# The maxima of an attention kernel reach the shift row of q by small transfers instead of through TensorE

## The chip, the cores and the metric

One core of a Trainium2 chip runs the whole kernel. The metric is the time of one execution on the device in microseconds (us); lower is better. TensorE multiplies matrices, VectorE, ScalarE and GpSimd compute elementwise and reduce, SyncE (SP) issues transfers and waits. Memory on the chip is SBUF (128 partitions) and PSUM, into which TensorE writes.

## The reference

Masked attention of 512 targets over 512 neighbours, with 8 heads of 16 numbers each, an output projection, a residual and a layer norm:

```
msg = h_neigh[None] + E[edge_types]              # edge_types = adj, 0 or 1
q = (x @ Wq.T + bq).reshape(512, 8, 16)
k = (msg @ Wk.T + bk).reshape(512, 512, 8, 16)
v = (msg @ Wv.T + bv).reshape(512, 512, 8, 16)
scores = einsum('bhd,bnhd->bhn', q, k) / 4
mask = adj[:, None, :] == 0
attn = softmax(where(mask, -1e9, scores)); attn = where(mask, 0, attn)
out = einsum('bhn,bnhd->bhd', attn, v).reshape(512, 128) @ Wo.T + bo
result = layernorm(x + out)
```

Only pairs with adj = 1 count, so k and v are needed with E[1] alone. Each row of targets needs the maximum of its unmasked scores, head by head, before the exponential.

## The kernel before

**Tiling.** The work is cut into 8 macros: macro m is the target tile m // 2 (128 targets) with the four heads of group q = m % 2. Each of a macro's four heads g has its own strip of 32 partitions: 16 numbers of the head and 16 spare rows. In k_sb the spare rows hold -1, in q_sb they hold 0.

**Stages of a macro.** `units(m, heads)` multiplies q by k with targets on the partitions, one PSUM bank `ps_u[g]` for each head. `unit_max(m, g)` on VectorE adds the mask and takes the maximum over the neighbours, one number for each target, into a column of `peak`. `turn_peaks(m)` on TensorE turns these columns into rows, four matmuls by an identity into bank `ps_u[3]`; `shift(m)` on VectorE adds them to q and writes `qs`, so that row 16 of each strip holds the maximum. `scores(m, heads)` multiplies again, with neighbours on the partitions, by `qs`: the row of -1 in k subtracts the maximum. `exp(m, g)` on ScalarE reads one of three banks `ps_s`; `mask_probs(m, g)` on GpSimd multiplies by the adjacency for most heads, and for the others `mask_scores` on TensorE adds a mask ahead of the scores. `values(m)` on TensorE multiplies by v, with a column of ones for the sum, and `copy_o(m)` moves the result out of PSUM. The end turns, normalises, projects, adds the residual, and takes the layer norm in three parts.

**Order.** Each engine's instructions are written out by hand and run in that order, with semaphores between engines. TensorE's loop turn p (from 2 to 7) is: units(p, [0, 1]), scores(p-2, [2, 3]), turn_peaks(p-1), values(p-3, [0, 1]), mask_scores(p-1, [0]), units(p, [2, 3]), scores(p-1, [0, 1]), values(p-3, [2, 3]). Before the loop stand units and turn_peaks of macro 0, units of macro 1, scores(0, [0, 1]) and the projection of v (line 576), whose copy by ScalarE (line 297) lets GpSimd make `v_ones` (line 219) and then mask. VectorE takes the four maxima of a macro in turn, with shift(m-1) after the first.

A score bank is free for (m, g) when the exponential three places before it is done, so scores(m, [0, 1]) also wait for exp(m-1, 2).

**Queues.** SP issues nine loads in a row at the start (adjacency, its transpose, x and bo among them) and then only waits for the results, which it stores. ScalarE's queue carries four more loads. `peak` has two slots of 128 columns, of which four are used.

Of the kernel before, what the change touches and what calls it, by code (L numbers as in the profile page):

```python
# [17 lines left out]
DH = D // H  # L18
NT = BN // P
QUAD = 4  # L20
STRIP = P // QUAD
MACROS = 2 * BT // P
# [27 lines left out]
def by_pool(m, g):  # L50
    return g in POOL_HEADS[m]
# [6 lines left out]
def attention_kernel(nc, kin, qin, vin, x, bv, bo, adj, adj_t, out):  # L58
    with ExitStack() as ctx:
        def sb(name, shape, dt=F32):  # L60
            return ctx.enter_context(nc.sbuf_tensor(name, shape, dt))
# [4 lines left out]
        def sem(name):  # L66
            return ctx.enter_context(nc.semaphore(name))
# [16 lines left out]
        msg = sb("msg", [P, BN])  # L84
        k_sb = sb("k_sb", [P, 2, BN])
        q_sb = sb("q_sb", [P, 2, BT])
        qs = sb("qs", [P, MACROS, P])
        minus = sb("minus", [P, 1])
        k_less = sb("k_less", [P, 2])
        k_bias = sb("k_bias", [P, 2])  # L90
# [4 lines left out]
        zeros = sb("zeros", [P, BN], BF16)  # L95
        one = sb("one", [P, 1])
        masked = sb("masked", [P, QUAD, BN], BF16)
        peak = sb("peak", [P, 2, P])
        probs = sb("probs", [P, MACROS, QUAD, NT, P])
        o_sb = sb("o_sb", [P, MACROS, P])  # L100
        r_denom = sb("r_denom", [P, MACROS, QUAD])
# [24 lines left out]
        mask0_ready, mask_ready, mask_t_ready = sem("mask0_ready"), sem("mask_ready"), sem("mask_t_ready")  # L126
        unit_scored = [sem(f"unit_scored{g}") for g in range(QUAD)]
        unit_maxed = [sem(f"unit_maxed{g}") for g in range(QUAD)]
        peak_turned, shifted = sem("peak_turned"), sem("shifted")
        scored = [sem(f"scored{g}") for g in range(QUAD)]  # L130
        exped, pool_masked = sem("exped"), sem("pool_masked")
# [14 lines left out]
        def strip(g):  # L146
            return slice(STRIP * g, STRIP * (g + 1))
# [4 lines left out]
        def tile(i):  # L152
            return slice(P * i, P * (i + 1))
# [1 line left out]
        def score_bank(m, g):  # L155
            return ps_u[g] if m == LASTM else ps_s[(QUAD * m + g) % 3]

        def turned_peaks(m, pair):

            return ps_u[3 if m < LASTM else 2 * pair][:, 0:P]  # L160

        def sum_of(m):
            return ps_s[0][:, 0:P] if m == LASTM - 1 else o_sum
# [14 lines left out]
        @block.sync  # L178
        def _(sp):
            sp.dma_start(qin_sb[:, 0:QX + P], qin[:, 0:QX + P]).then_inc(qin_in[0], 16)  # L180
            adj_v = adj.rearrange("(i p) n -> p i n", p=P)
            adj_t_v = adj_t.rearrange("(t p) b -> p t b", p=P)

            def load_adj(i):
                sp.dma_start(adj_sb[:, i, :], adj_v[:, i, :]).then_inc(adj_in[i], 16)

            def load_adj_t(half):
                bs = slice(2 * P * half, 2 * P * (half + 1))
                sp.dma_start(adj_t_sb[:, :, bs], adj_t_v[:, :, bs]).then_inc(adj_t_in[half], 16)

            load_adj(0)
            sp.dma_start(vin_sb[:], vin).then_inc(vin_in, 16)
            load_adj_t(0)
            load_adj(1)
            load_adj(2)
            load_adj_t(1)
            load_adj(3)
            sp.dma_start(x_sb[:], x.rearrange("(i p) d -> p i d", p=P)).then_inc(x_in, 16)
            sp.dma_start(bo_sb[:], bo.partition_broadcast(P)).then_inc(bo_in, 16)

            out_v = out.rearrange("(i p) d -> p i d", p=P)
# [128 lines left out]
        def _(dve):  # L330
# [4 lines left out]
            nc.vector.memset(peak[:], 0.0).then_inc(peak_zeroed, 1)  # L335
# [25 lines left out]
            def unit_max(m, g):  # L361
                if m % 2 == 0 and g == 0:
                    if m == 0:
                        dve.wait_ge(mask0_ready, 1)
                        dve.wait_ge(peak_zeroed, 1)
                    else:
                        dve.wait_ge(mask_ready, m // 2)
                dve.wait_ge(unit_scored[g], m + 1)
                if m:
                    dve.wait_ge(unit_maxed[g], m)  # L370
                at = STRIP * g + DH
                nc.vector.tensor_tensor_reduce(masked[:, g, :], ps_u[g][:], mask_max[:, m // 2, :], 1.0, FLOOR,  # L372
                                               ALU.add, ALU.max, peak[:, m % 2, at:at + 1]).then_inc(unit_maxed[g], 1)

            def shift(m):
                dve.wait_ge(q_act, 1 + m % 2 if m < 2 else 3 + m % 2)
                dve.wait_ge(peak_turned, m + 1)
                nc.vector.tensor_tensor(qs[:, m, :], turned_peaks(m, 0), q_sb[:, m % 2, tile(m // 2)],  # L378
                                        ALU.add).then_inc(shifted, 1)

            def shift_last(pair):
                dve.wait_ge(peak_turned, LASTM + 1 + pair)
                rows = slice(2 * STRIP * pair, 2 * STRIP * (pair + 1))
                nc.vector.tensor_tensor(qs[rows, LASTM, :], turned_peaks(LASTM, pair)[rows, :],
                                        q_sb[rows, LASTM % 2, tile(LASTM // 2)], ALU.add).then_inc(shifted, 1)

            for m in range(MACROS):
                unit_max(m, 0)
                if m:
                    shift(m - 1)  # L390
                unit_max(m, 1)
                unit_max(m, 2)
                if m == LASTM:
                    shift_last(0)
                unit_max(m, 3)
# [70 lines left out]
        def _(pe):  # L466
# [23 lines left out]
            def turn_peaks(m, heads=range(QUAD)):  # L490
                for g in heads:
                    pe.wait_ge(unit_maxed[g], m + 1)
                if m < LASTM:
                    pe.wait_ge(unit_maxed[3], m + 1)
                for g in heads:
                    last = nc.tensor.matmul(turned_peaks(m, heads[0] // 2)[strip(g), :], peak[:, m % 2, strip(g)],  # L496
                                            ident32[:], start=True, stop=True)
                last.then_inc(peak_turned, 1)

            def bank_free(m, g):  # L500
                sn = QUAD * m + g
                if m == LASTM:
                    pe.wait_ge(unit_maxed[g], MACROS)
                    pe.wait_ge(shifted, MACROS + g // 2)
                elif sn >= 3:
                    pe.wait_ge(exped, sn - 2)

# [6 lines left out]

            def scores(m, heads):
                q = m % 2
                pe.wait_ge(shifted, m + 1 + (m == LASTM))
                for g in heads:
                    if by_pool(m, g):
                        bank_free(m, g)  # L520
                for t in range(NT):
                    for g in heads:
                        last = nc.tensor.matmul(score_bank(m, g)[:, tile(t)], k_sb[strip(g), q, tile(t)],  # L523
                                                qs[strip(g), m, :], start=by_pool(m, g), stop=True,
                                                skip_group_check=True)
                        if t == NT - 1:
                            last.then_inc(scored[g], 1)
# [50 lines left out]
            for p in range(2, MACROS):  # L578
                units(p, [0, 1])
                if p == 2:  # L580
                    pe.wait_ge(v_copied, 1)
                scores(p - 2, [2, 3])
                turn_peaks(p - 1)
                if p == 3:
                    pe.wait_ge(v_ready, 1)
                    pe.wait_ge(ones_ready, 1)
                if p >= 3:
                    values(p - 3, [0, 1])
                mask_scores(p - 1, [0])
                units(p, [2, 3])  # L590
                scores(p - 1, [0, 1])
                if p == LASTM:
                    turn_peaks(LASTM, [0, 1])
# [4 lines left out]
            turn_peaks(LASTM, [2, 3])  # L598
# [79 lines left out]
```

## Time and profile before

| | us |
|---|---|
| median of 3 runs | 61.87 |
| the runs | 61.74, 61.87, 63.24 |
| the profiled execution | 61.74 |
| its span | 59.7 |
| TensorE matmul busy | 50.5 |
| TensorE weight load busy | 33.9 |
| VectorE busy | 32.9 |
| ScalarE busy | 30.0 |
| GpSimd busy | 28.2 |

The span is the time between the first and the last instruction of the profiled execution; some 2.0 us lie around it. Busy times of the engines overlap, and TensorE's matmuls overlap among themselves, so that a busy time is not a rate: what decides at a place is which wait ended last there. PE is TensorE, PEld its loading of weights, DVE VectorE, ACT ScalarE, POOL GpSimd; a q behind an engine's name is its queue of instructions or transfers.

### The profile page before, as it was taken

How to read it: one execution, taken by the hardware profiler on the slowest of the kernel's cores; microseconds unless marked ns; L12 is line 12 of the kernel's file. 1: busy time of each engine (PE TensorE's matmuls, PEld its weight loads, DVE VectorE, ACT ScalarE, POOL GpSimd, SP SyncE). 2: the span in 40 equal slices, each digit the busy share in tenths (PEclk: the TensorE clock that was granted, in tenths of full speed). 3: DMA queues.
4: the chain of work that ended last, by engine and by line, in shares of the span. 5: the costliest groups of instructions: out<-in, count | busy, mean ns of one | idle time of the engine just before them, and what ended most of it. 6: DMA issues, size and time to landing. Idle time of an engine off the chain costs nothing.

```text
span 59.7 us, 1814 instructions
## 1 busy us (share of the span) xinstructions
PE 50.5 (85%) x707; PEld 33.9 (57%) x707; DVE 32.9 (55%) x121; ACT 30.0 (50%) x59; POOL 28.2 (47%) x33
## 2 busy tenths in 40 slices
PE   2999798999999949999999999999999999544100
PEld 0328353359669627797787777768657877332000
DVE  3205369548067950666865864874810157579930
ACT  0277209075952990564695891861851895011010
POOL 4500000000399999999886999777397000000000
PEclk9999999999999999999999999999999999999655
DMA  0799569971000000000000000000000000000131
GB/s 0 151 392 330 148 215 388 365 247 49 0 11 0 5 0 0 0 11 0 0 0 11 0 5 0 0 11 0 0 0 11 0 0 0 0 0 11 35 97 44
DMA packets 3736, 3.79 MB, mean 63 GB/s; under 512 B 272, under 2 KB 3088, under 8 KB 3728
## 3 DMA queue, kind: packets, MB, share of 16 engines
q1 hardware_dynamic: 3152, 3.02, 15.6%
q10 hardware_dynamic: 576, 0.66, 3.6%
q8 instruction: 6, 0.10, 0.6%
q14 instruction: 2, 0.02, 0.1%
HBM read 3.41 MB, written 0.26 MB: 62 GB/s over the span
## 4 chain that ended last, share of the span: by engine, by line
PE 75%; DVE 8%; POOL 5%; issue 4%; ACT 3%; ACTq 0%; POOLq 0%
PE ps_s L523 16%; PE ps_u L487 15%; PE ps_o L541 12%; PE ps_u L469 6%; POOL probs L228 5%; PE ps_s L512 4%; PE ps_u L496 4%; PE ps_s L475 3%; PE ps_s L478 3%; PE ps_u L523 2%; DVE stats L432 2%; ACT probs L268 2%; PE ps_s L576 2%; PE ps_s L541 2%; PE ps_u L512 2%
## 5 line engine op out<-in xcount | busy, mean ns | idle before, releaser
L372 DVE CUSTOM_DVE_ANT_0 masked<-ps_u,mask_max 128x512 bf16<-128x512 f32 x32 | 21.3, 687 | 11.9 <-PE ps_u L487 9.2
L228 POOL TENSOR_TENSOR probs<-probs,adj_t_sb 128x512 int32<-128x512 int32 x19 | 23.8, 1280 | 3.2 <-ACT probs L268 3.0
L268 ACT ACTIVATE probs<-ps_s 128x512 f32<-128x512 f32 x28 | 15.2, 596 | 11.7 <-PE ps_s L523 11.7
L487 PE MATMUL ps_u<-k_sb,q_sb 32*128 32x512 f32 x64 | 17.1, 635 | 0.6 <-ACT q_sb L280 0.4
L523 PE MATMUL ps_s<-qs,k_sb 32*128 32x128 f32 x224 | 16.2, 282 | 0.0
L523 PEld LDWEIGHTS ps_s<-qs,k_sb 32*128 32x128 f32 x224 | 13.8, 186 | 2.1 <-issue 0.7
L541 PE MATMUL ps_o<-probs,v_ones 128*32 128x128 f32 x224 | 8.7, 276 | 0.8 <-POOL probs L228 0.8
L219 POOL TENSOR_TENSOR v_ones<-v_sb,bv_sb 128x512 f32<-128x512 f32 x1 | 1.3, 1279 | 13.6 <-ACT v_sb L297 13.6
L487 PEld LDWEIGHTS ps_u<-k_sb,q_sb 32*128 32x128 f32 x64 | 4.9, 183 | 4.1 <-issue 2.7
L541 PEld LDWEIGHTS ps_o<-probs,v_ones 128*32 128x32 f32 x224 | 5.9, 109 | 1.8 <-issue 1.2
L469 PE MATMUL ps_u<-zeros 128*128 128x512 bf16 x8 | 3.4, 612 | 1.2 <-DVE zeros L331 1.2
L322 ACT ACTIVATE std<-mean_var,eps 128x1 f32<-128x1 f32 (+1 forms) x3 | 0.9, 295 | 6.2 <-DVE mean_var L435 6.2
L496 PE MATMUL ps_u<-ident,peak 128*32 128x128 f32 x64 | 3.8, 285 | 0.0
L512 PE MATMUL ps_s<-mask_t,ident 128*128 128x512 bf16 x9 | 3.3, 388 | 0.0
L378 DVE TENSOR_TENSOR qs<-ps_u,q_sb 128x128 f32<-128x128 f32 x7 | 2.0, 291 | 1.7 <-PE ps_u L496 1.5
L268 ACT ACTIVATE probs<-ps_u 128x512 f32<-128x512 f32 x4 | 2.1, 603 | 1.4 <-PE ps_u L523 1.4
L372 DVE DVE_READ_ACCUMULATOR2_ANT peak<- 128x1 f32 x32 | 2.7, 83 | 0.0
L469 PEld LDWEIGHTS ps_u<-zeros 128*128 128x128 bf16 x8 | 1.0, 141 | 2.8 <-issue 1.7
L247 ACT ACT_TABLE_LOAD x1 | 1.3, 1283 | 2.6 <-issue 2.6
L263 ACT ACTIVATE mask_t<-adj_t_sb 128x512 bf16<-128x512 int32 x4 | 2.5, 634 | 0.0
L496 PEld LDWEIGHTS ps_u<-ident,peak 128*32 128x32 f32 x64 | 1.4, 108 | 1.7 <-issue 0.8
L420 DVE TENSOR_SCALAR o_sb<-ps_o,guard 128x128 f32<-128x128 f32 x2 | 0.7, 350 | 3.0 <-PE ps_o L541 3.0
(74 smaller groups left out, 47.1 us busy)
## 6 DMA issues: line engine op xcount, KB each, us to landing
adj_sb<-adj SPq DMA_DIRECT2D x4, 256.0 KB, 8.6
adj_t_sb<-adj_t SPq DMA_DIRECT2D x2, 512.0 KB, 9.0
kin_sb<-kin ACTq DMA_DIRECT2D x1, 322.0 KB, 3.8
x_sb<-x SPq DMA_DIRECT2D x1, 256.0 KB, 9.9
qin_sb<-qin SPq DMA_DIRECT2D x1, 193.0 KB, 3.6
qin_sb<-qin ACTq DMA_DIRECT2D x1, 192.0 KB, 4.8
vin_sb<-vin SPq DMA_DIRECT2D x1, 128.0 KB, 4.6
out<-y_sb SPq DMA_DIRECT2D x1, 128.0 KB, 1.9
```

What stands on the lines that cost most here:

```text
L228: nc.gpsimd.tensor_tensor(p, p, adj_t_sb[:, :, tile(m // 2)], ALU.mult).then_inc(pool_masked, 1)
L263: nc.scalar.activation(mask_t[:, :, tile(i)], adj_t_sb[:, :, tile(i)], ACT.Copy, bias=-BIG, scale=BIG).then_inc(mask_t_ready, 1)
L268: nc.scalar.activation(probs[:, m, g, :, :], score_bank(m, g)[:].rearrange("p (t b) -> p t b", t=NT), ACT.Exp, scale=SCALE).then_inc(exped, 1)
L372: nc.vector.tensor_tensor_reduce(masked[:, g, :], ps_u[g][:], mask_max[:, m // 2, :], 1.0, FLOOR, ALU.add, ALU.max, peak[:, m % 2, at:at + ...
L378: nc.vector.tensor_tensor(qs[:, m, :], turned_peaks(m, 0), q_sb[:, m % 2, tile(m // 2)], ALU.add).then_inc(shifted, 1)
L469: nc.tensor.matmul(ps_u[0][:], zeros[:, 0:P], zeros[:], start=True, stop=True)
L475: nc.tensor.matmul(to, w_k[q], h_t[:, cols], start=True, stop=True).then_inc(k_proj, 1)
L487: nc.tensor.matmul(ps_u[g][:], q_sb[strip(g), q, tile(i)], k_sb[strip(g), q, :], start=True, stop=True).then_inc(unit_scored[g], 1)
L496: last = nc.tensor.matmul(turned_peaks(m, heads[0] // 2)[strip(g), :], peak[:, m % 2, strip(g)], ident32[:], start=True, stop=True)
L512: nc.tensor.matmul(score_bank(m, g)[:], ident[:], mask_t[:, :, tile(m // 2)], start=True, stop=False, skip_group_check=True)
L523: last = nc.tensor.matmul(score_bank(m, g)[:, tile(t)], k_sb[strip(g), q, tile(t)], qs[strip(g), m, :], start=by_pool(m, g), stop=True, sk ...
L541: last = nc.tensor.matmul(sum_of(m)[strip(g), :], v_ones[:, t, QUAD * q + g, :], probs[:, m, g, t, :], start=(t == 0), stop=(t == NT - 1))
```

## The change

For macros 0 to 6, turn_peaks and shift are gone. `unit_max` writes the maximum of (m, g) to a plain column `peak[:, m, g]`. SP, which has issued its loads by then, waits for each maximum in turn and issues a transfer from that column (128 partitions, one number each) into row 32g + 16 of q_sb, 128 numbers in one partition; the four transfers of a macro count up one semaphore `peak_in[m]`. `scores(m)` wait for all four and multiply by q_sb itself. The last macro keeps its turn through TensorE and its add, with `last_peak` and a `qs` of one macro. `units(m, [3])` waits no longer for the shift, and the wait for the identity (`consts_ready`) now stands before a projection of q.

```diff
-        qs = sb("qs", [P, MACROS, P])
+        qs = sb("qs", [P, P])
-        peak = sb("peak", [P, 2, P])
+        peak = sb("peak", [P, LASTM, QUAD])
+        last_peak = sb("last_peak", [P, P])
+        peak_in = [sem(f"peak_in{m}") for m in range(LASTM)]
...
             sp.dma_start(bo_sb[:], bo.partition_broadcast(P)).then_inc(bo_in, 16)
+
+            for m in range(LASTM):
+                for g in range(QUAD):
+                    sp.wait_ge(unit_maxed[g], m + 1)
+                    row = STRIP * g + DH
+                    sp.dma_start(q_sb[row:row + 1, m % 2, tile(m // 2)], peak[:, m, g:g + 1]).then_inc(peak_in[m], 16)
...
-                at = STRIP * g + DH
+                if m < LASTM:
+                    to = peak[:, m, g:g + 1]
+                else:
+                    dve.wait_ge(peak_zeroed, 1)
+                    to = last_peak[:, STRIP * g + DH:STRIP * g + DH + 1]
                 nc.vector.tensor_tensor_reduce(masked[:, g, :], ps_u[g][:], mask_max[:, m // 2, :], 1.0, FLOOR,
-                                               ALU.add, ALU.max, peak[:, m % 2, at:at + 1]).then_inc(unit_maxed[g], 1)
-
-            def shift(m):
-                dve.wait_ge(q_act, 1 + m % 2 if m < 2 else 3 + m % 2)
-                dve.wait_ge(peak_turned, m + 1)
-                nc.vector.tensor_tensor(qs[:, m, :], turned_peaks(m, 0), q_sb[:, m % 2, tile(m // 2)],
-                                        ALU.add).then_inc(shifted, 1)
+                                               ALU.add, ALU.max, to).then_inc(unit_maxed[g], 1)
...
                 unit_max(m, 0)
-                if m:
-                    shift(m - 1)
                 unit_max(m, 1)
...
                         pe.wait_ge(unit_maxed[g], m)
-                        if g == 3:
-                            pe.wait_ge(shifted, m)
...
-                pe.wait_ge(shifted, m + 1 + (m == LASTM))
+                if m < LASTM:
+                    pe.wait_ge(peak_in[m], 16 * QUAD)
+                    shifted_q = q_sb[:, q, tile(m // 2)]
+                else:
+                    pe.wait_ge(shifted, 2)
+                    shifted_q = qs[:]
...
             pe.wait_ge(consts_ready, 2)
-            turn_peaks(0)
             pe.wait_ge(q_act, 3)
...
                 scores(p - 2, [2, 3])
-                turn_peaks(p - 1)
```

On TensorE, just before the loop, this stood around the peaks of macro 0 (qin_sb is the projection of q, line 496 turn_peaks, 523 scores, 576 the projection of v):

```order
L487 MATMUL ps_u<-k_sb,q_sb 128x512 [waits unit_maxed1]
L496 MATMUL ps_u<-ident,peak 32x128 [waits unit_maxed2,unit_maxed3,unit_maxed1,unit_maxed0,consts_ready]
L496 MATMUL ps_u<-ident,peak 32x128 x3
L478 MATMUL ps_s<-qin_sb 128x384 [waits q_act]
L487 MATMUL ps_u<-k_sb,q_sb 128x512 [waits unit_maxed2]
L487 MATMUL ps_u<-k_sb,q_sb 128x512 [waits shifted,unit_maxed3]
L523 MATMUL ps_s<-qs,k_sb 128x128 [waits shifted,q_act]
L523 MATMUL ps_s<-qs,k_sb 128x128 x7
L576 MATMUL ps_s<-vin_sb,msg 128x128 [waits msg_ready,vin_in]
```

And this stands there now:

```order
L489 MATMUL ps_u<-k_sb,q_sb 128x512 [waits unit_maxed1]
L482 MATMUL ps_s<-qin_sb 128x384 [waits q_act,consts_ready]
L489 MATMUL ps_u<-k_sb,q_sb 128x512 [waits unit_maxed2]
L489 MATMUL ps_u<-k_sb,q_sb 128x512 [waits unit_maxed3]
L528 MATMUL ps_s<-q_sb,k_sb 128x128 [waits peak_in0,q_act]
L528 MATMUL ps_s<-q_sb,k_sb 128x128 x7
L580 MATMUL ps_s<-vin_sb,msg 128x128 [waits msg_ready,vin_in]
```

The four turning matmuls are gone, and the scores, with the projection of v behind them, wait for the transfers of macro 0. In each loop turn the four matmuls of line 496 go in the same way, between scores and values.

On SP, the end of the loads and what comes behind them, before:

```order
L198 DMA x_sb<-x 128x4x128
L199 DMA bo_sb<-bo 128x128
L204 DMA out<-y_sb 128x2x128 [waits y_ready]
L204 DMA out<-y_sb 128x128 [waits y_ready] x2
L59 UNCONDITIONAL_BRANCH [waits y_out]
```

And now, of which the four transfers stand seven times:

```order
L200 DMA x_sb<-x 128x4x128
L201 DMA bo_sb<-bo 128x128
L207 DMA q_sb<-peak 1x128x1 [waits unit_maxed0]
L207 DMA q_sb<-peak 1x128x1 [waits unit_maxed1]
L207 DMA q_sb<-peak 1x128x1 [waits unit_maxed2]
L207 DMA q_sb<-peak 1x128x1 [waits unit_maxed3]
```

Nothing of SP's is moved; 28 transfers stand between its loads and its stores, on the same queue.

## Rows read from the trace of the kernel before

**Rows 1.** Page: busy tenths of TensorE and its granted clock in 40 slices of 1.49 us.
```profile
PE   2999798999999949999999999999999999544100
...
PEclk9999999999999999999999999999999999999655
```

**Rows 2.** Timeline of TensorE, 26.3 to 41 us: start us, us, line, out<-in, count.
```profile
27.47 0.70 PE L487 MATMUL ps_u<-k_sb,q_sb 32*128 32x512 f32 x2
27.48 0.71 PE L523 MATMUL ps_s<-qs,k_sb 32*128 32x128 f32 x8
...
31.76 0.70 PE L487 MATMUL ps_u<-k_sb,q_sb 32*128 32x512 f32 x2
31.82 0.71 PE L523 MATMUL ps_s<-qs,k_sb 32*128 32x128 f32 x8
...
36.05 0.70 PE L487 MATMUL ps_u<-k_sb,q_sb 32*128 32x512 f32 x2
36.06 0.71 PE L523 MATMUL ps_s<-qs,k_sb 32*128 32x128 f32 x8
...
40.38 0.71 PE L523 MATMUL ps_s<-qs,k_sb 32*128 32x128 f32 x8
```

**Rows 3.** Timelines of VectorE and ScalarE in the loop; in brackets the idle time before.
```profile
25.57 0.08 DVE L372 DVE_READ_ACCUMULATOR2_ANT peak<- 128x1 f32 x1
...
29.86 0.08 DVE L372 DVE_READ_ACCUMULATOR2_ANT peak<- 128x1 f32 x1
...
26.43 1.09 ACT L268 ACTIVATE probs<-ps_s 128x512 f32<-128x512 f32 x2 [0.56 <-PE ps_s L523]
...
31.07 1.10 ACT L268 ACTIVATE probs<-ps_s 128x512 f32<-128x512 f32 x2
...
35.01 1.08 ACT L268 ACTIVATE probs<-ps_s 128x512 f32<-128x512 f32 x2
...
39.39 1.09 ACT L268 ACTIVATE probs<-ps_s 128x512 f32<-128x512 f32 x2 [0.66 <-PE ps_s L523]
```

**Rows 4.** Group of shift: busy us, mean ns, idle; then the chain: start, us.
```profile
L378 DVE TENSOR_TENSOR qs<-ps_u,q_sb 128x128 f32<-128x128 f32 x7 | 2.0, 291 | 1.7 <-PE ps_u L496 1.5
...
26.43 0.35 PE ps_u L496 x8
```

**Rows 5.** SP's last load, the stores, and VectorE's last instruction.
```profile
6.48 0.82 SPq L199 DMA_DIRECT2D bo_sb<-bo  x1
...
bo_sb<-bo SPq DMA_DIRECT2D x1, 64.0 KB, 8.5
...
DMA to landing us min/median/max: 1.6/1.7/1.9
...
57.39 0.34 DVE L443 TENSOR_SCALAR y_sb<-res,mean_var,rstd 128x128 f32<-128x128 f32 x1
57.76 0.33 SPq L204 DMA_DIRECT2D out<-y_sb  x1
```

**Rows 6.** Timelines of the engines up to values(0).
```profile
10.36 0.08 DVE L372 DVE_READ_ACCUMULATOR2_ANT peak<- 128x1 f32 x1
...
12.91 1.16 PE L523 MATMUL ps_s<-qs,k_sb 32*128 32x128 f32 x16
...
15.20 0.60 ACT L297 ACTIVATE v_sb<-ps_s 128x512 f32<-128x512 f32 x1
...
15.95 1.28 POOL L219 TENSOR_TENSOR v_ones<-v_sb,bv_sb 128x512 f32<-128x512 f32 x1 [13.63 <-ACT v_sb L297]
17.17 12.50 POOL L228 TENSOR_TENSOR probs<-probs,adj_t_sb 128x512 int32<-128x512 int32 x10
...
22.29 0.64 PE L541 MATMUL ps_o<-probs,v_ones 128*32 128x128 f32 x16 [0.80 <-POOL probs L228]
```

**Rows 7.** SP's queue on the page; stretches with clock, DMA share and GB/s.
```profile
q1 hardware_dynamic: 3152, 3.02, 15.6%
...
14.00:14.50 0.50, 0.50 (x6) 0.50 (x5) 0.50 (x3) 0.40 (x1) 0.00 (x0) 1.00 0.17 45
```

More of the change, by code:

```diff
@@ L156, in score_bank, with turned_peaks @@
             return ps_u[g] if m == LASTM else ps_s[(QUAD * m + g) % 3]
-        def turned_peaks(m, pair):
-            return ps_u[3 if m < LASTM else 2 * pair][:, 0:P]
+        def turned_peaks(pair):
+            return ps_u[2 * pair][:, 0:P]
         def sum_of(m):
@@ L334, in _ @@
             nc.vector.memset(minus[:], 1.0).then_inc(set_up, 1)
-            nc.vector.memset(peak[:], 0.0).then_inc(peak_zeroed, 1)
+            nc.vector.memset(last_peak[:], 0.0).then_inc(peak_zeroed, 1)
             dve.wait_ge(set_up, 2)
@@ L364, in unit_max @@
                         dve.wait_ge(mask0_ready, 1)
-                        dve.wait_ge(peak_zeroed, 1)
                     else:
@@ L370, in unit_max @@
                     dve.wait_ge(unit_maxed[g], m)
-                at = STRIP * g + DH
-                nc.vector.tensor_tensor_reduce(masked[:, g, :], ps_u[g][:], mask_max[:, m // 2, :], 1.0, FLOOR,
-                                               ALU.add, ALU.max, peak[:, m % 2, at:at + 1]).then_inc(unit_maxed[g], 1)
-            def shift(m):
-                dve.wait_ge(q_act, 1 + m % 2 if m < 2 else 3 + m % 2)
-                dve.wait_ge(peak_turned, m + 1)
-                nc.vector.tensor_tensor(qs[:, m, :], turned_peaks(m, 0), q_sb[:, m % 2, tile(m // 2)],
-                                        ALU.add).then_inc(shifted, 1)
+                if m < LASTM:
[3 more added lines that the diff above has]
+                    to = last_peak[:, STRIP * g + DH:STRIP * g + DH + 1]
+                nc.vector.tensor_tensor_reduce(masked[:, g, :], ps_u[g][:], mask_max[:, m // 2, :], 1.0, FLOOR,
+                                               ALU.add, ALU.max, to).then_inc(unit_maxed[g], 1)
             def shift_last(pair):
-                dve.wait_ge(peak_turned, LASTM + 1 + pair)
+                dve.wait_ge(q_act, 4)
+                dve.wait_ge(peak_turned, 1 + pair)
                 rows = slice(2 * STRIP * pair, 2 * STRIP * (pair + 1))
-                nc.vector.tensor_tensor(qs[rows, LASTM, :], turned_peaks(LASTM, pair)[rows, :],
+                nc.vector.tensor_tensor(qs[rows, :], turned_peaks(pair)[rows, :],
                                         q_sb[rows, LASTM % 2, tile(LASTM // 2)], ALU.add).then_inc(shifted, 1)
@@ L484, in units, with turn_last_peaks @@
                         pe.wait_ge(unit_maxed[g], m)
-                        if g == 3:
-                            pe.wait_ge(shifted, m)
                     nc.tensor.matmul(ps_u[g][:], q_sb[strip(g), q, tile(i)], k_sb[strip(g), q, :],
                                      start=True, stop=True).then_inc(unit_scored[g], 1)
-            def turn_peaks(m, heads=range(QUAD)):
+            def turn_last_peaks(heads):
                 for g in heads:
-                    pe.wait_ge(unit_maxed[g], m + 1)
-                if m < LASTM:
-                    pe.wait_ge(unit_maxed[3], m + 1)
+                    pe.wait_ge(unit_maxed[g], MACROS)
                 for g in heads:
-                    last = nc.tensor.matmul(turned_peaks(m, heads[0] // 2)[strip(g), :], peak[:, m % 2, strip(g)],
+                    last = nc.tensor.matmul(turned_peaks(heads[0] // 2)[strip(g), :], last_peak[:, strip(g)],
                                             ident32[:], start=True, stop=True)
@@ L503, in bank_free @@
                     pe.wait_ge(unit_maxed[g], MACROS)
-                    pe.wait_ge(shifted, MACROS + g // 2)
+                    pe.wait_ge(shifted, 1 + g // 2)
                 elif sn >= 3:
@@ L523, in scores @@
                         last = nc.tensor.matmul(score_bank(m, g)[:, tile(t)], k_sb[strip(g), q, tile(t)],
-                                                qs[strip(g), m, :], start=by_pool(m, g), stop=True,
+                                                shifted_q[strip(g), :], start=by_pool(m, g), stop=True,
                                                 skip_group_check=True)
@@ L592, in _ @@
                 if p == LASTM:
-                    turn_peaks(LASTM, [0, 1])
+                    turn_last_peaks([0, 1])
                 if p >= 3:
@@ L597, in _ @@
             scores(LASTM - 1, [2, 3])
-            turn_peaks(LASTM, [2, 3])
+            turn_last_peaks([2, 3])
             mask_scores(LASTM, range(QUAD))
```

## The prediction

> **What bounds the kernel now.** I read four views in this order. First the page, for which engine is full and when: TensorE is at nine or more tenths from about 22 to 51 us, at a clock of 9 tenths or more until 55 us [rows 1]. Then the chain of waits: of all its pieces only a few are not TensorE's, and the longest of those is GpSimd's masking of macro 0, which ends just ahead of the first values matmul [rows 6]. Then the timelines of TensorE, VectorE and ScalarE through the loop, to find in each turn which wait would end last if TensorE had less to do. Last the queue of the loads, since the change puts new transfers behind them.
>
> So there are two stretches. **Up to 22.3 us** the end is set by a chain: the scores of macro 0 (12.91), the value projection behind them on TensorE, ScalarE's copy of v (15.20), v_ones on GpSimd (15.95), then masking back to back from 17.17, whose first four pieces belong to macro 0; TensorE sat idle 0.80 us for it before values(0) at 22.29 [rows 6]. **From 22.3 us** TensorE's order of instructions sets the pace, one loop turn in about 4.3 us [rows 2].
>
> I write S3 to S6 for the start of scores(m, [0, 1]) of macros 3 to 6, and U4 to U6 for the start of units(m, [2, 3]). Before: S3 27.48, S4 31.82, S5 36.06, S6 40.38; U4 27.47, U5 31.76, U6 36.05 [rows 2].
>
> **What is removed.** Seven calls of turn_peaks below the last macro, four matmuls each, go from TensorE. The chain of waits gives one call 0.35 us (eight passes, at 26.43) [rows 4], so 2.45 us of work in all. How much of that is on the path is another matter:
> - turn_peaks(0) is ahead of scores(0), where a later arrival decides (below): nothing.
> - turn_peaks(1) and (2) lie before values(0), which waits for GpSimd: nothing.
> - turn_peaks(3) to (6) lie in the full stretch. But scores(m, [0, 1]) also need the bank of exp(m-1, 2). S4 at 31.82 came 0.15 us after the end of exp(3, 2), 31.07 + 0.60 (a pair takes 1.10 and overlaps a little, one alone 0.60); ScalarE had no idle time ahead of it, since the two mask conversions of that turn stand there [rows 3]. So S4 was already bound by ScalarE, and turn_peaks(4) was free. By the same 0.15 us S3 can't come before 26.43 + 0.60 + 0.15 = 27.18.
>
> So with peaks that cost no time: S3 27.18; S4 = S3 + 4.34 (ScalarE's distance, 31.82 - 27.48) = 31.52; S5 = S4 + 3.94 (exp(4, 2) at 35.01 + 0.75, less 31.82) = 35.46; S6 = S5 + 4.08 (exp(5, 2) at 39.39 + 0.75, less 36.06) = 39.54, against 40.38. The most that the loop can give is **0.84 us**, not 2.45.
>
> Seven shifts go from VectorE, 291 ns each, 2.0 us [rows 4]. VectorE waited 1.7 us for them in all, and it waits for TensorE before most maxima too, so they are worth nothing by themselves. The smaller memset and the plain columns of peak change nothing measurable: they stand before anything waits.
>
> **What is added.** 28 transfers on SP's queue, each 128 elements of 4 bytes from 128 partitions into one row. The trace shows no such transfer. The nearest is the last store of the output, 128 rows: VectorE ends at 57.39 + 0.34 = 57.73, SP issues at 57.76, and landing takes 1.6 us (median of three 1.7, the longest 1.9) [rows 5]. So a hop from the end of a maximum to the matmul that waits is h = 0.03 + 1.6 to 1.7 + some 0.05 for the waiting engine: 1.7 to 1.8, and I take **1.75**. 
>
> The Trainium skill (DMA: Bandwidth & Descriptors, section Anatomy of one DMA) gives about 2.0 us as the fixed cost of a transfer, most of it confirmation of the write. With that figure for the hop the loop below would gain next to nothing instead of half a microsecond, and the sum would be about 64.3; the store's 1.6 us in this trace speaks for less.
>
> **The loop with a hop.** max(m, 3) ends 2.47 us after units(m, [2, 3]) start: 29.86 + 0.08 = 29.94, less U4 27.47 [rows 2, 3]; for macro 3 it ended at 25.65. TensorE reaches U4 at 27.47 - 0.35 = 27.12, U5 at S3 + 3.93 (31.76 - 27.48 - 0.35) and U6 at S4 + 3.88 (36.05 - 31.82 - 0.35). With h = 1.75:
> - S3 = later of 27.18 and 25.65 + 1.75 = 27.40
> - S4 = later of 27.40 + 4.34 = 31.74 and 27.12 + 2.47 + 1.75 = 31.34
> - U5 = 31.33, S5 = later of 31.74 + 3.94 = 35.68 and 31.33 + 4.22 = 35.55
> - U6 = 35.62, S6 = later of 35.68 + 4.08 = 39.76 and 35.62 + 4.22 = 39.84
>
> S6 comes 0.54 us sooner than 40.38, all else equal. The same four lines give -0.84 with h = 1.5, -0.04 with 2.0, +0.56 with 2.3 and +1.96 with 3.0. What is queued behind a waiting scores(m, [0, 1]) on TensorE is everything: values(m-2), the next units, and through them VectorE and ScalarE. After S6 the order is as before; the last macro still turns its peaks.
>
> **The start.** This is the largest term. max(0, 3) ends at 10.36 + 0.08 = 10.44, when SP has long issued all its loads; the last (bo_sb, issued at 6.48) lands 8.5 us later, at 14.98, and the DMA engines still move load data at 14.0 to 14.5 us (17% of their time) [rows 5, 7]. The four transfers of macro 0 go into the same queue behind these. I take it that a queue serves in order: they land no sooner than 14.98, plus their own pieces. Each engine has 4 x 8 of them; the 3152 packets of that queue took 47 ns on average (15.6% of 16 x the span of 59.7 us [rows 7]), at about 960 bytes each, so 32 are between near nothing and 1.5 us. I take 0.4, as they are tiny, and 0.05 for the wait: scores(0) start at 15.43 instead of 12.91, **+2.5 us** (bounds +2.1 and +3.6). Behind the waiting scores(0) on TensorE stand the value projection, and so v, v_ones and all of macro 0's masking: the chain above shifts whole. Nothing in it has slack: each piece began as the one before ended, GpSimd's masks run back to back. Macro 1's transfers come after the loads and two loop stages ahead of their use, and likewise macro 2's.
>
> The Trainium skill states the same rule (same page, section Queues, rings and completion order: on each DMA engine the descriptors of SP's queue are consumed in ring order). No row of this trace tests it with a small transfer behind large ones.
>
> **Sum.** Against the profiled execution, 61.74 (span 59.7 and 2.04 around it): + 2.5 - 0.54 = 63.7. The median of the three runs lies 0.13 higher, so I forecast **63.8**.
>
> **Rivals.**
> *A, the start is not delayed:* the small transfers don't queue behind the loads (another ring, or engines that are already drained). Then macro 0's land at 10.44 + 1.75 = 12.19, before the 12.91 at which scores(0) ran anyway, the chain comes up to 0.35 us sooner, and the loop gives its 0.54: 61.87 - 0.9 = **61.0**. For it: not all 16 engines are busy from 13 us on. Against it: a transfer counts as landed only when its last engine is through, and bo's was at 14.98. It decides if landing of macro 0 comes before about 13.2. This is the case on the other side.
> *B, the small transfers are slow:* 128 separate pieces of 4 bytes, written into one partition. With a hop of 2.3: +0.56 in the loop and about +3.0 at the start, 65.4; with 3.0: +1.96 and +3.7, **67.5**. For it: no row shows a transfer of such pieces. Against it: the stores' 128 pieces of 512 bytes need 1.6 to 1.9 us.
> *C, TensorE's clock falls in the new wait:* TensorE is idle from about 12.9 to 15.4. At the end of the trace it falls to half once TensorE is nearly idle from 51 us on, about 4 us later [rows 1], so 2.5 us should not be enough. If it does fall, a stretch of 3 us at 1.2 GHz costs 1.5 us more: 65.3.
>
> **How the numbers follow.** Forecast 0.62 (63.1 with the low bounds of hop and start, 65.0 with a hop of 2.0 and an arrival 0.6 later), A 0.12, B 0.20 of which half beyond 66, C 0.06. The range 62.7 to 66.0 leaves out A and the slow half of B, two in ten; its low end lies 0.4 under 63.1, since that bound rests on a single landing time. A measurement of this kernel can tell about 2% from no change, 1.2 us: faster means below 60.6, slower above 63.1. A lies mostly within 2% (0.08 of 0.12), and the low end of the forecast adds 0.06 to that: faster 0.04, same 0.14, slower 0.82.
>
> **What would show it.** In the profile of the changed kernel: scores(0, [0, 1]) begin at about 15.4 (A: before 13.2; B: after 16); TensorE waits about 2.5 us there, v_ones and values(0) each come 2.5 us later than before; from values(0) to the end of the work is 0.5 us shorter; landing of a peak transfer in the loop is 1.6 to 1.7 us after its issue; TensorE waits a little before S3 and S6 and none before S4. The forecast is wrong if the landings of macro 0 don't wait for the loads, or if a landing in the loop takes over 2.2 us.

## The result and the profile after

| | before | after |
|---|---|---|
| median, us | 62.39 (12 runs, 61.69 to 64.51) | 70.38 (12 runs, 67.44 to 72.67) |
| profiled execution, us | 61.74 | 69.36 |
| its span, us | 59.7 | 67.3 |
| mean granted clock of TensorE | 0.97 | 0.93 |

The change makes the kernel slower by 8.8%: the ratio of the times is 1.088 with a 95% interval of 1.079 to 1.097. Ratios here are taken over each kernel's fast runs, those within 1.5% of its fastest, while medians are of all runs and lie further apart (70.38 against 62.39, a factor of 1.128). Forecast were 63.8 us, with a range of 62.7 to 66.0. The sign was right and the size was not.

The page of the changed kernel, with slices of 1.68 us, against [rows 1] and the first of [rows 7]:

```profile
span 67.3 us, 1697 instructions
...
PE   2999798900699999499999999799999999925200
...
PEclk9999999998555699999999999999999999999955
...
q1 hardware_dynamic: 7184, 3.03, 17.7%
...
PE 56%; DMA 14%; DVE 11%; issue 7%; POOL 6%; ACT 2%; POOLq 0%; DVEq 0%; ACTq 0%
```

Two things stand in the first half. TensorE has a hole at about 15 us, and behind it a clock that had been near full is at half for some 7 us. SP's queue carries 4032 packets more: 28 transfers of 144, so 128 pieces of 4 bytes each and 16 more that I take for the engines' signals. That a DMA holds 14% of the chain that ended last is new. The longest pieces of that chain (start, us, what), in order:

```profile
11.14 6.08 DMA q_sb<-peak
17.36 2.08 PE ps_s L528 x16
19.43 2.02 PE ps_s L580 x8
...
40.43 3.40 DMA q_sb<-peak
43.87 1.16 PE ps_s L528 x16
```

The first is the last transfer of macro 0, the second that of macro 5. TensorE's timeline at the places that answer to [rows 2] and [rows 6] (start, us, line, out<-in, count, idle time before):

```profile
17.36 2.08 PE L528 MATMUL ps_s<-q_sb,k_sb 32*128 32x128 f32 x16 [3.73 <-DMA q_sb<-peak]
...
28.55 0.65 PE L546 MATMUL ps_o<-probs,v_ones 128*32 128x128 f32 x16 [0.91 <-POOL probs L236]
...
33.91 0.49 PE L528 MATMUL ps_s<-q_sb,k_sb 32*128 32x128 f32 x4
...
38.26 0.38 PE L528 MATMUL ps_s<-q_sb,k_sb 32*128 32x128 f32 x2
...
43.87 1.16 PE L528 MATMUL ps_s<-q_sb,k_sb 32*128 32x128 f32 x16 [0.57 <-DMA q_sb<-peak]
...
47.94 0.71 PE L528 MATMUL ps_s<-q_sb,k_sb 32*128 32x128 f32 x8
```

Scores(0) start at 17.36 instead of 12.91, and take 2.08 us instead of 1.16. Values(0) start at 28.55 instead of 22.29. The last y_sb ends at 65.02 + 0.34 = 65.36 instead of 57.73. The profiled execution of the changed kernel lies between its fastest run (67.44) and its median. The 7.63 us between the two profiled executions split at two marks: **+4.45** to the start of scores(0), **+1.81** from there to values(0), **+1.37** from values(0) to the end.

The middle term is the clock. Two stretches of the changed kernel, with the columns of [rows 7]:

```profile
15.00:17.30 2.30, 0.00 (x0) 0.00 (x0) 0.00 (x0) 0.00 (x0) 0.00 (x0) 0.78 0.09 2
17.30:23.70 6.40, 6.34 (x45) 5.55 (x45) 0.22 (x1) 2.21 (x4) 1.47 (x2) 0.55 0.00 0
```

No engine works in the first; in the second TensorE is full, at a granted clock of 0.55, nearly all of it at the lower level of 1.2 GHz. SP's queue (start, us for the issues), for [rows 5]:

```profile
4.66 2.38 SPq L200 DMA_DIRECT2D x_sb<-x  x1
7.08 1.03 SPq L201 DMA_DIRECT2D bo_sb<-bo  x1
9.29 2.45 SPq L207 DMA_DIRECT2D q_sb<-peak  x4
```

The time to landing of bo_sb, and then of the 28 transfers:

```profile
DMA to landing us min/median/max: 9.5/9.5/9.5
```

```profile
DMA to landing us min/median/max: 1.9/2.2/6.1
```

bo_sb took 9.5 us to land, to 16.58 (before: 8.5, to 14.98). The last of macro 0's four transfers, issued at 11.14, landed 6.08 us later at 17.22, after bo_sb. All four count up one semaphore, so that only the last landing of a macro can be told for sure. The other 24 transfers took 1.9 us at best.

### The profile page after: what moved, and what is told of

Read it like the earlier page. It is cut to its first block, busy times and chain, and to the rows that moved or that the text cites. A ratio compares the mean times of both kernels' runs of the same rounds, so it can differ in the third digit from the quotient of the medians.

```text
span 67.3 us, 1697 instructions
## 1 busy us (share of the span) xinstructions
PE 53.7 (80%) x651; PEld 36.2 (54%) x651; DVE 30.9 (46%) x114; ACT 30.0 (45%) x59; POOL 28.2 (42%) x33
## 4 chain that ended last, share of the span: by engine, by line
PE 56%; DMA 14%; DVE 11%; issue 7%; POOL 6%; ACT 2%; POOLq 0%; DVEq 0%; ACTq 0%
DMA q_sb<-peak 14%; PE ps_s L528 14%; PE ps_o L546 10%; PE ps_u L489 8%; POOL probs L236 5%; PE ps_u L473 5%; DVE masked L383 4%; PE ps_s L512 3%; PE ps_s L580 3%; PE ps_s L479 2%; PE ps_u L512 2%; PE ps_u L528 2%; DVE stats L436 2%; PE ps_s L546 2%; DVE res L430 2%
## 5 line engine op out<-in xcount | busy, mean ns | idle before, releaser
L383 DVE CUSTOM_DVE_ANT_0 masked<-ps_u,mask_max 128x512 bf16<-128x512 f32 x32 | 20.8, 688 | 22.2 <-PE ps_u L489 12.1
L528 PE MATMUL ps_s<-q_sb,k_sb 32*128 32x128 f32 x224 | 17.6, 298 | 4.3 <-DMA q_sb<-peak 4.3
L528 PEld LDWEIGHTS ps_s<-q_sb,k_sb 32*128 32x128 f32 x224 | 15.0, 201 | 7.5 <-issue 5.9
L489 PE MATMUL ps_u<-k_sb,q_sb 32*128 32x512 f32 x64 | 17.7, 664 | 0.6 <-ACT q_sb L288 0.4
L479 PE MATMUL ps_s<-kin_sb 128*128 128x256 f32 (+1 forms) x6 | 2.8, 591 | 0.0
L482 PE MATMUL ps_s<-qin_sb 128*128 128x128 f32 (+1 forms) x8 | 2.3, 393 | 0.0
L580 PE MATMUL ps_s<-vin_sb,msg 128*128 128x128 f32 x8 | 2.1, 441 | 0.0
```

The costliest lines, as they stand in the source:

```text
L479: nc.tensor.matmul(to, w_k[q], h_t[:, cols], start=True, stop=True).then_inc(k_proj, 1)
L482: nc.tensor.matmul(to, w_q[q], x_t[:, cols], start=True, stop=True).then_inc(q_proj, 1)
L580: last = nc.tensor.matmul(ps_s[2][:, tile(t)], msg[:, tile(t)], vin_sb[:, 0:D], start=True, stop=True)
```

## The experiments

All kernels below, except the changed one itself, are the kernel before plus a list of the macros whose maxima go by transfer; the others keep turn_peaks and shift. The maxima of the listed ones go to a column of their own:

```diff
+BY_DMA = [0]
...
+        column = sb("column", [P, LASTM, QUAD])
...
+            for m in BY_DMA:
+                send_peaks(m)      # SP, behind its loads: the four transfers of the change
...
-                if m:
+                if m and m - 1 not in BY_DMA:
                     shift(m - 1)
...
-                turn_peaks(p - 1)
+                if p - 1 not in BY_DMA:
+                    turn_peaks(p - 1)
```

With the list 0 to 6 this is the change. For each experiment the same three marks are read; S0 is the start of scores(0), V0 that of values(0), y the end of the last y_sb.

| kernel | time (runs), us | ratio to before, 95% | S0 | V0 − S0 | y − V0 |
|---|---|---|---|---|---|
| before | 62.39 (12) | | 12.91 | 9.38 | 35.44 |
| after | 70.38 (12) | 1.088 [1.079, 1.097] | 17.36 | 11.19 | 36.81 |
| e1: macro 0 | 68.19 (4) | 1.080 [1.067, 1.093] | 16.44 | 13.41 | 36.11 |
| e2: 1 to 6 | 65.75 (4) | | 12.92 | 9.35 | 37.02 |
| e3: 0 to 6, loads behind | 65.30 (4) | | 13.11 | 9.37 | 36.87 |
| e4: 0 to 6, TensorE kept busy | 70.40 (4) | 1.108 [1.074, 1.143] | 16.28 | 9.36 | 39.35 |
| e5: 1 to 6, by pairs | 62.89 (4) | | 13.94 | 9.37 | 36.14 |
| e6: macro 0, ScalarE's queue | 67.91 (4) | 1.093 [1.085, 1.102] | 16.18 | 12.29 | 35.49 |
| e7: 3 to 6, by pairs | 61.97 (10) | 0.992 [0.986, 0.999] | 13.95 | 9.35 | 34.71 |
| e8: 0 and 3 to 6, by pairs, loads behind | 61.14 (4) | 0.985 [0.975, 0.994] | 12.94 | 9.37 | 34.73 |
| e9: macro 0, TensorE kept busy | 65.68 (4) | 1.056 [1.049, 1.063] | 16.45 | 9.36 | 35.52 |
| e10: macro 0, x and bo behind | 66.25 (4) | | 15.55 | 11.19 | 35.52 |
| e11: 3 to 6, not by pairs | 63.72 (4) | 1.022 [1.013, 1.031] | 13.32 | 9.36 | 36.58 |
| e12: e8 again | 61.24 (6) | 0.977 [0.969, 0.984] | 13.61 | 9.36 | 34.72 |

The marks are those of one profiled execution each, the times medians of all runs; where no ratio stands, too few runs could be compared for one. One of e7's ten runs took 144.04 us; nothing on record explains it. S0 of 13.3 to 14 in e5, e7, e11 and e12 is a whole start that came 0.4 to 1.0 us later, with no wait for a transfer in it; that is why the table goes by distances behind it.

### e1 and e2: which half of the change costs what

e1 has the list [0]. In e2 it is all but macro 0:

```diff
-BY_DMA = [0]
+BY_DMA = [1, 2, 3, 4, 5, 6]
```

> Only macro 0 goes by transfers, macros 1 to 6 turn through TensorE as before. Theory S (the cost is at the start: the first transfers land behind the loads, and TensorE's clock falls while it waits): most of the loss is here, 66 to 69 us, with scores(0) at 16 to 18 us, the granted clock at half for a few us after it, and values(0) at 27 to 29. Theory L (the cost is in the loop, by slow transfers): under 64 us, since the loop is as before.

> Macro 0 turns through TensorE, macros 1 to 6 go by transfers. Theory S: near the kernel before, 61.5 to 63.5 us, values(0) near 22.3, no fall of the clock before the end. Theory L: 64 us or more, with TensorE waiting for transfers in the loop by over 2 us in sum.

Macro 0 alone makes up most of the loss: 8.0% of the 8.8% by the ratios, 5.8 us (68.19 against 62.39) of the 8.0 by the medians. In its profile S0 comes at 16.44 and V0 − S0 grows by 4.03, more than in the changed kernel. Page and window of e1:

```profile
PEclk9999999965555555558999999999999999997555
```

```profile
16.40:29.80 13.40, 13.36 (x101) 10.81 (x105) 3.61 (x11) 5.72 (x11) 7.44 (x6) 0.50 0.01 1
29.85:31.20 1.35, 1.35 (x23) 0.69 (x13) 0.71 (x2) 0.72 (x2) 0.97 (x1) 0.50 0.00 0
```

For 13.4 us up to V0, and 1.4 behind it, TensorE is full and at exactly half clock. In e2's profile neither the start nor the clock suffers, and the loop still loses 1.58 us. It has one wait for a transfer, at macro 3:

```profile
29.07 1.16 PE L549 MATMUL ps_s<-q_sb,k_sb 32*128 32x128 f32 x16 [0.70 <-DMA q_sb<-column]
```

So the terms of the split are two independent losses, and the loop does not give what was forecast. The profiled execution of e2 took 63.22 us; its other three runs took 65.61 to 66.02, at granted clocks of 0.933 to 0.955 against its 0.951. Their times are those of theory L, the waits in the profile are not; what these runs lost is not shown.

### e3: the loads issued behind the transfers

```diff
             load_adj(1)
+            for m in BY_DMA:
+                if m <= 1:
+                    send_peaks(m)
             load_adj(2)
```

> All seven macros go by transfers, but the last five loads of SP (three of adjacency, x, bo) are issued behind the transfers of macros 0 and 1. Theory S with the queue as its cause: macro 0 lands about 2 to 2.5 us after its last maximum, near 12.7, scores(0) start near 13, the clock stays up, and the time is 61.5 to 63.5 us. If the queue is not the cause (the transfers are slow by themselves at that place, or held up by other traffic): scores(0) still start after 15.5, and the time stays above 66.

SP has ten loads in all; the last five are behind the transfers here. S0 goes back to 13.11, 0.20 behind before: ahead of those loads macro 0's transfers cost next to nothing. The loop still loses 1.43. The clock fell all the same, in the 1.37 us up to V0 (22.48) in which TensorE waited for GpSimd:

```profile
PEclk9999999999999975699999999999999999998555
```

```profile
22.25:22.45 0.20, 0.00 (x0) 0.01 (x1) 0.00 (x0) 0.05 (x1) 0.20 (x2) 0.50 0.07 15
```

This wait is 0.80 us before. It grows to 1.36 or 1.37 in e2 to e5, where TensorE has no peaks of macros 1 and 2 to turn and reaches V0 sooner. The clock fell at it in e3 and e5 and stayed up in e2 and e4, so the length of a wait alone does not decide. In e2, behind V0:

```profile
22.30:26.00 3.70, 3.70 (x70) 2.88 (x72) 1.31 (x4) 1.34 (x3) 3.70 (x4) 1.00 0.02 0
```

Two of e3's four runs took 66.74 and 68.05 us against 63.31 in the profile, so its median, 65.30, lies above the 63.5 expected; what they lost is not shown.

### e4: TensorE kept busy in the wait

```diff
             pe.wait_ge(q_act, 4)
+            for _ in range(10):
+                nc.tensor.matmul(ps_o[:], zeros[:, 0:P], zeros[:], start=True, stop=True)
             scores(0, [0, 1])
```

> As the changed kernel, with ten extra matmuls of zeros (128x512, bf16) on TensorE between units(1, [2, 3]) and scores(0), where it waits. They compute nothing that is used. If half of the loss at the start is the clock: granted clock 1.0 from 15 to 24 us, scores(0) still at 16 to 17.5, 1.16 us long instead of 2.08, and the time 1.5 to 3 us below the changed kernel's, 66 to 68. If the clock is a symptom without price: no change, 69 to 71.

Half of this came: V0 − S0 is back at 9.36 and the 1.8 us are saved. The total, expected at 66 to 68 us, is no lower, since the loop lost 3.91 us against before. Two waits for a transfer stand in it, and the clock fell behind the first:

```profile
32.71 1.16 PE L549 MATMUL ps_s<-q_sb,k_sb 32*128 32x128 f32 x16 [0.98 <-DMA q_sb<-column]
...
43.50 1.16 PE L549 MATMUL ps_s<-q_sb,k_sb 32*128 32x128 f32 x16 [0.33 <-DMA q_sb<-column]
```

```profile
34.00:36.00 2.00, 2.00 (x32) 1.65 (x26) 0.00 (x0) 2.00 (x5) 0.87 (x1) 0.54 0.04 0
36.00:38.00 2.00, 2.00 (x31) 1.15 (x26) 1.31 (x4) 1.37 (x3) 0.85 (x2) 0.61 0.00 0
```

With the loop's own waits in the way this kernel can't price the clock. e9 does it without them.

### e9: the same with macro 0 alone

The edit of e4 on e1, so that no transfer is left in the loop.

> As e1 (only macro 0 by transfers) with the ten unused matmuls of zeros in the wait before scores(0), so that the loop has no transfers in it and only the clock differs from e1. If the fallen clock costs what e1's trace suggests (values(0) 13.4 us after scores(0) instead of 9.4): values(0) 9.4 us after the start of scores(0), granted clock 1.0 from 16 to 30 us, and a time of 63 to 65.5 us against e1's 66.6 to 69.8. If the clock costs nothing by itself: 66.5 or more.

S0 is the same as in e1 (16.45 against 16.44). The window from there to V0:

```profile
16.40:25.80 9.40, 8.57 (x101) 6.27 (x102) 3.98 (x13) 6.33 (x12) 6.32 (x6) 1.00 0.01 2
```

The same 101 matmul records take 9.4 us at full clock and 13.4 at half. The price of the clock in e1's profile is 13.41 − 9.36 = 4.05 us up to V0, and some 0.6 behind it (36.11 − 35.52). That execution, 69.83 us, had the lowest granted clock of e1's four, 0.83; the others had 0.88 to 0.91, and e9's stayed at 0.96. So the usual price is less: the medians differ by 2.5 us (68.19 and 65.68), and the ratios, 1.080 and 1.056, by 0.024 or some 1.5 us, with intervals apart. What e9 still loses, 3.1 to 3.3 us against before (65.68 against 62.39, or the 62.62 of its own comparison), is the late arrival: 16.45 − 12.91 = 3.54.

### e6: is it the order within SP's queue?

```diff
-            for m in BY_DMA:
-                send_peaks(m)
...
+            for g in range(QUAD):      # on ScalarE, behind its copy of q
+                act.wait_ge(unit_maxed[g], 1)
+                row = STRIP * g + DH
+                act.dma_start(q_sb[row:row + 1, 0, tile(0)], column[:, 0, g:g + 1]).then_inc(peak_in[0][0], 16)
             act.wait_ge(q_proj, 4)
```

> As e1 (only macro 0 by transfers), but ScalarE issues the four transfers on its own queue, between its third and fourth copy of q; nothing stands in that queue by then, while SP's loads still keep the DMA engines busy. If the order within SP's queue is what delays macro 0: landing 2 to 3 us after issue, scores(0) at 13 to 14.5, 62 to 64.5 us. If it is the busy engines, whatever the queue: scores(0) after 15.5, and 66 to 69 us as e1.

From another queue the transfers land just as late. Rows of ScalarE's queue, SP's last load, its landing, and the scores:

```profile
10.35 2.48 ACTq L303 DMA_DIRECT2D q_sb<-column  x4
```

```profile
6.85 0.88 SPq L208 DMA_DIRECT2D bo_sb<-bo  x1
```

```profile
DMA to landing us min/median/max: 8.6/8.6/8.6
```

```profile
16.18 2.08 PE L544 MATMUL ps_s<-q_sb,k_sb 32*128 32x128 f32 x16 [2.64 <-DMA q_sb<-column]
```

bo lands at 6.85 + 8.6 = 15.45, and scores(0) start 0.73 later. In e1 the same distance is 16.44 − (6.72 + 9.0) = 0.72, in the changed kernel 17.36 − 16.58 = 0.78. The queue makes no difference. Nor do the small transfers stand still behind the loads. Of their 576 packets on ScalarE's queue, q10, 498 are served from 12 to 14 us, beside the loads on q1:

```profile
q1 hardware_dynamic: 589, 0.35, 61.9%
q10 hardware_dynamic: 498, 0.00, 15.6%
```

A transfer has landed when its last engine is through, and that comes after the loads' last.

The Trainium skill (DMA: Bandwidth & Descriptors, section Queues, rings and completion order) says that a transfer's signal lands only after every earlier write of that engine, across its queues, and that SP's and ScalarE's transfers run on the same 16 engines. The trace agrees, with 0.73 us from one queue and 0.72 from the other.

### e10: only the last two loads moved

```diff
             load_adj(3)
+            send_peaks(0)
             sp.dma_start(x_sb[:], x.rearrange("(i p) d -> p i d", p=P)).then_inc(x_in, 16)
```

> As e1, but the last two loads alone (x and bo, 0.32 MB) are issued behind macro 0's transfers. If scores(0) start 0.7 us after the last load that is ahead of them has landed, as in the changed kernel, e1 and e6: they start about 0.8 us sooner than in e1, near 15.3 to 15.7, 0.7 us after the landing of adjacency tile 3. If they are late for another reason: 16.4 as in e1.

scores(0) start at 15.55, 0.9 sooner than in e1 and in the range expected. The last load ahead is now the last piece of the adjacency, issued at 4.43 and landed 10.1 us later at 14.53. The distance to it is 1.02 us, not the 0.7 expected; x and bo were issued from 11.34 on and in flight by then, and whether they held the transfers up is not shown. Three quarters of the delay remain, as that load lands late itself. Even the shorter wait let the clock fall:

```profile
15.55 2.08 PE L555 MATMUL ps_s<-q_sb,k_sb 32*128 32x128 f32 x16 [2.39 <-DMA q_sb<-column]
```

One run of four kept its clock (0.975) and took 63.52 us; the other three, near 0.90, took 66.1 to 66.5.

### e5, e7 and e11: the shared wait in the loop

The change lets scores(m, [0, 1]) wait for all four transfers of a macro, though they need two. By pairs:

```diff
-                                 column[:, m, g:g + 1]).then_inc(peak_in[m][0], 16)
+                                 column[:, m, g:g + 1]).then_inc(peak_in[m][g // 2], 16)
...
-                    for h in [0]:
-                        pe.wait_ge(peak_in[m][h], 16 * QUAD)
+                    for h in sorted({g // 2 for g in heads}):
+                        pe.wait_ge(peak_in[m][h], 16 * QUAD // 2)
```

e5 does this for macros 1 to 6, e7 for 3 to 6; e11 is e7 without the pairs.

> As e2 (macro 0 through TensorE, 1 to 6 by transfers), but with a semaphore for each pair of heads: scores(m, [0, 1]) wait only for the transfers of heads 0 and 1, whose maxima end some 2 us earlier. If the loss in the loop is the wait for slow transfers (theory H: a hop of 1.9 us that is at times above 3): the waits before scores vanish, and the span is 1.5 to 2.3 us below e2's 61.2, 58.9 to 59.7. If the loop lost its time otherwise (ScalarE, GpSimd, the order of TensorE): the span stays near 61.

> Only macros 3 to 6 by transfers, in pairs of heads; macros 0 to 2 through TensorE, so that nothing is behind the loads and TensorE does not idle longer before values(0). By the prediction's own account of the loop with peaks that cost no time: 0.84 us below before, a span near 58.9 and a time near 61.0. If slow transfers still hold the pairs up: 61.5 to 62.5.

> As e7 (macros 3 to 6 by transfers, the rest through TensorE), but with one semaphore for all four heads as in the changed kernel. If the loop loses its gain to transfers that a fetch of instructions holds up: from values(0) to the end of the span 38.0 to 39.5 us (before 37.41, e7 36.60), a time of 62.5 to 64, and each wait of TensorE over 0.3 us falls on a transfer of 2.9 us or more beside a fetch. If pairs made no difference: as e7, 61.0 to 62.

In e7 no wait for a transfer is left on TensorE, and y − V0 is 0.73 us shorter than before. The whole is less of a gain, 61.97 us at the median where 61.0 was expected, as the profiled start came 1.0 us late. e11, with the same transfers and four of them in one wait, is 1.87 us longer than e7 (36.58 against 34.71), and the first scores that need them show it:

```profile
27.65 1.13 PE L508 MATMUL ps_u<-k_sb,q_sb 32*128 32x512 f32 x4
29.11 1.16 PE L549 MATMUL ps_s<-q_sb,k_sb 32*128 32x128 f32 x16 [0.33 <-DMA q_sb<-column]
```

The ratios agree: 0.992 for the one and 1.022 for the other, intervals well apart. e5 missed its expectation of the profiled span. It has no wait for a transfer either, but its start came 1 us late, and its clock fell behind the wait for GpSimd of 1.37 us ahead of V0; its best run, 61.23 us, kept the clock (0.972).

### e8 and e12: the version that the account points to

Macro 0 by transfer ahead of most loads, macros 1 and 2 as before (turn_peaks there costs nothing), 3 to 6 by pairs:

```diff
-BY_DMA = [3, 4, 5, 6]
+BY_DMA = [0, 3, 4, 5, 6]
...
             load_adj(1)
+            send_peaks(0)
             load_adj(2)
```

> As e7, and macro 0 by transfers too, with the last five loads of SP issued behind the transfers of macro 0. If macro 0 is then no longer late, scores(0) start up to 0.35 us earlier than before (12.55) and the time is 60.5 to 61.0; if the delayed loads or a fallen clock cost something, 61.5 to 63.

> The kernel of e8 again, in five rounds, to see whether it beats the kernel before. If e8's 0.985 holds: a ratio of 0.98 to 0.99 with an interval below 1. If it was chance: an interval that holds 1.

Its page and TensorE's timeline where macro 3's and later scores start:

```profile
PEclk9999999999999999999999999999999999999755
```

```profile
22.31 0.64 PE L573 MATMUL ps_o<-probs,v_ones 128*32 128x128 f32 x16 [0.79 <-POOL probs L253]
...
27.29 0.71 PE L555 MATMUL ps_s<-q_sb,k_sb 32*128 32x128 f32 x8
...
31.63 0.60 PE L555 MATMUL ps_s<-q_sb,k_sb 32*128 32x128 f32 x6
...
35.53 0.71 PE L555 MATMUL ps_s<-q_sb,k_sb 32*128 32x128 f32 x8
...
39.60 0.71 PE L555 MATMUL ps_s<-q_sb,k_sb 32*128 32x128 f32 x8
```

It beats the kernel before in both series: 0.985 [0.975, 0.994] and 0.977 [0.969, 0.984]. The intervals lie below 1, the second ratio just under the 0.98 to 0.99 expected; whether the gain is as much as 2% stays open. In e8's profile macro 0's transfers land in 1.9 to 2.0 us. S0 at 12.94 misses the 12.55 expected: from the end of max(0, 3) it is 2.12 us (10.82 to 12.94) instead of 2.47, but the maxima came 0.38 later than before. What is gained is in the loop, 0.71.

## Why the prediction missed

Against 63.70 us, the forecast for the profiled execution, 69.36 leaves 5.66 us: 1.95 in the start (4.45 for 2.5), 1.81 for the clock (for nothing), and 1.91 in the loop (+1.37 for −0.54).

**The direction and its first cause held.** Macro 0's transfers land behind the loads, and scores(0), v, v_ones and values(0) shift as one chain. In e9, where only the arrival is late, V0 − S0 is 9.36 against 9.38: nothing in that chain had slack, as forecast. Rival A, no delay, was wrong.

**Mis-sized: the arrival, +2.5 forecast, +4.45 measured.** The step took bo's landing at 14.98 from the one trace and added 0.45. From the 15.43 forecast to 17.36 it is 1.93 us: 1.60 are bo's own landing (16.58), and 0.33 the transfers' distance behind it (0.78 for 0.45). Landings of bo in the kernels without an early transfer go from 14.85 (e2) to 15.56 (e7), so 14.98 was near the low end of what happens anyway, and 16.58 lies beyond all of them, with SP's issue of x taking 2.38 us instead of 1.51. With early transfers behind all loads bo lands at 15.3 to 15.8 (e1, e4, e6, e9); whether the small pieces slow the loads is open. Arrivals in those kernels are 16.2 to 16.5, inside the bound of +3.6. The reason given, service in order within SP's queue, was not what the delay needs: e6 has the same one from another queue.

**Failed: the clock.** Rival C had 0.06, because the clock at the end of the trace fell some 4 us after TensorE had become nearly idle [rows 1], from which I took 2.5 us as too little. Here it fell in a wait of 3.73 us, in e6 in one of 2.64 and in e10 in one of 2.39. The step read one fall at the end of the kernel as if it were a limit. Its price was set too low as well: 1.5 us forecast, 1.81 in the changed kernel's profile, over 4 in e1's, because TensorE was full at half clock for up to 14.8 us (e1, 16.4 to 31.2) and not 3. Why the falls differ so in length is open. The changed kernel's runs have granted clocks of 0.83 to 0.93, against 0.97 in the profiled execution before. But its two fastest, 67.44 and 67.51 us, had 0.91, below the 0.925 of the profiled one at 69.36, so the clock does not explain the scatter by itself.

**Mis-sized: the hop, 1.75 forecast, 2.0 measured, and now and then 3.5.** From the end of max(3, 3) at 31.83 + 0.08 to scores(3) at 33.91 it is 2.0 us. Put into the formula of the prediction, that gives S3 at 5.36 us behind V0 and S4 at 9.70; measured are 5.36 (33.91) and 9.71 (38.26). S5 waited for the one slow hop: max(5, 3) ended at 40.40, scores came at 43.87, 3.47 us later. With that the formula gives S5 at 15.23 and S6, 4.08 later, at 19.31 behind V0; measured are 15.32 and 19.39 (47.94), against 18.09 before. So the usual hop turns the forecast gain of 0.54 into 0.04, and one slow hop turns that into a loss of some 1.3 of the 1.37 us. The waits were forecast before S3 and S6; the one that left TensorE idle stood before S5. The bound of 2.3 did not hold such a hop, which only rival B's 3.0 came near, and the usual hop is about 2.0, so that slow pieces, B's reason, are not shown.

The Trainium skill's fixed cost of about 2.0 us (DMA: Bandwidth & Descriptors, section Anatomy of one DMA, there for transfers that GpSimd issues), which the prediction had set aside for the store's 1.6, was the better value for the hop: 2.0 measured in the loop, of which 1.9 are issue to landing.

**Held: what peaks that cost nothing can give.** 0.84 us at most, not the 2.45 of the matmuls. e8, in which no transfer is waited for, has S3 to S6 at 4.98, 9.32, 13.22 and 17.29 behind V0; the prediction's free peaks put them at 4.89, 9.23, 13.17 and 17.25. The loop gives 0.71.

**What stays open.** In the profiles the landings of 2.9 us or more in the loop fell together with a fetch of instructions of 16 KB that kept one DMA engine for 1.0 to 1.5 us (in e3 one of 4.0 us had loads in flight as well). In the changed kernel, macro 5's transfers were in flight in this stretch:

```profile
q1 hardware_dynamic: 131, 0.00, 7.1%
q8 instruction: 1, 0.02, 6.2%
```

Since a transfer lands when its slowest engine is through, that could do it. No kernel moved a fetch, so this is a coincidence in time and no shown cause. Why the loads land up to 1.7 us apart from run to run, and SP's issues of them take longer, I did not settle either.

## What to carry to other kernels

A small transfer between two engines' steps costs 2 us from the end of one to the start of the other, 3 to 4 now and then, and here it landed behind the large loads in flight, from SP's queue and from ScalarE's: it pays only where that much slack stands, with a wait for just the part that is needed, and with later loads issued behind it. A wait put ahead of TensorE's full stretch is to be priced twice, once for its length and once for the clock that may fall in it, which here cost 1.8 to over 4 us. And taking work off the full engine is worth what the next bound leaves, 0.84 of 2.45 us here, which one can work out from the trace before the change is made.

## What the runs showed of the hardware

- A transfer of 128 times 4 bytes, from 128 partitions into one, lands 1.9 us after its issue (changed kernel, e2, e7), now and then 3 to 3.8 (e2, e7). It is 144 packets. SP's issue of one takes 0.5 us (median of the 28 in the changed kernel, longest 1.09); the four of macro 0 took 2.45 us because they follow maxima 0.61 us apart.
- Loads in flight hold back what waits for a small transfer until about 0.75 us after the last of them has landed, from SP's queue and from ScalarE's alike (0.72 to 0.78; 1.02 in e10, with other loads behind). Ahead of them the landing takes 1.9 to 2.0 us from issue (e8).
- TensorE's clock went to half in waits of 2.4 to 3.7 us at the start, and in or just behind one of 1.37 us in e3 and e5; in e2 and e4 it stayed at 1.00 over the same wait. It stayed at half while TensorE was full again, for about 6 us in the changed kernel and 14.8 in e1. Ten matmuls on zeros in the wait kept it at 1.00 (e9).
